# A two-layer transformer kernel: the shared expert's weight preparation moved to other places, and the last additions and sums put in another order

## The chip, the cores and the metric

The program runs on one core of a Trainium2 chip. Five engines work beside one another: TensorE (PE) for matrix products, VectorE (DVE), ScalarE (ACT), GpSimd (POOL) and SyncE (SP), the last of which here only issues DMAs. The metric is the device time of one execution in microseconds (us), lower is better.

## The reference

One sequence of 1024 tokens with 512 features goes through two layers. Layer 0 has an attention between the heads of each token and a feed-forward part; layer 1 has a windowed causal attention (32 heads of 16, window 128) and a mixture of experts. After each part comes a residual sum and a layer norm. What the change touches is the border between the last two parts, and the end of the last one:

```python
x = _layernorm(x + _L1_attn_ref(x, Wq, Wk, Wv, Wo))
x = _layernorm(x + _L1_ffn_ref(x, gate_w, w_gate_up, w_down, shared_w_gate_up, shared_w_down))

# _L1_ffn_ref
gu_s = x2 @ shared_w_gate_up.T
g_s, u_s = jnp.split(gu_s, 2, axis=-1)
shared_out = jax.nn.silu(g_s) * u_s @ shared_w_down.T      # the shared expert, inner size 512
...                                                        # softmax over 16 logits, the best 2, combine weights
moe_out = jnp.einsum('eth,te->th', out_e, combine)         # routed experts, inner size 128
return moe_out + shared_out
```

## The kernel before

Everything is staged by hand: each engine has a program written out in its own order, and semaphores tie them together. Tokens are in T = 8 tiles of 128; G = 4 tiles are a group. Float32 weights that need precision are kept as two halves, a high part (a copy rounded to the matmul format, made by ACT) and a low part (what is left, made by DVE with one subtraction); a product of two such operands takes three matmuls.

**The attention of layer 1** runs as a loop over i from -1 to 7 with eight steps s in each. In iteration i, PE multiplies the row scores of tile i + 1 (`row_scores`, L582), from which DVE takes the row maxima (`row_maxima`, L1205), the key scores of tile i (`key_scores`, L595), whose exponentials ACT writes and POOL masks (L1860, L1863), and the weighing of the values (`weigh`, L610). The contexts of tile i - 1 are turned through the one-bank ring U (`context_rows`, L555, divided by DVE in `context_divided`, L1174), then the output projection and the residual sum follow. The rotated queries and keys take a way through memory: SP writes them out (`relay_rows`, L881, three DMAs for the keys and three for the queries of a tile), and POOL reads them back in stacked form (`stack_rows`, L1846, one DMA of 1024 KB for the keys, one for the queries). The row maxima go the same kind of way inside the core's memory (`stack_maxima`, L1852, two small DMAs for each half of the heads); `key_scores` of steps 0 and 4 wait for them.

**The shared expert's weights** come in SE = 4 pieces of 128 x 1536 values. `load_shared` (SP, L869) loads piece e into one of two buffers; `shared_high` (ACT) makes its high part, `shared_low` (DVE) its low part, and the semaphore `we_split` counts the low parts. `load_shared(2)` waits for the first low part and `load_shared(3)` for the second, since they take the same two buffers. The first buffer lies over the one from which SP's DMAs write out the last queries.

**The experts.** ITEMS lists 39 pieces of work: the four pieces of the shared expert for token group 0, the first for group 1, 31 blocks of routed tokens, and the three last pieces for group 1. PE does `up(k)` (two products of 12 matmuls for a shared piece, L343), ACT the silu, DVE the product with the second half and its split (L938, L1455, L938, which releases `act_ready`), and PE one item later `down(k - 1)` (L761), which adds to the four PSUM banks `acc`. POOL gathers the routed rows of the tokens, two DMAs a tile (`tile_gathered`, L1903). For tiles 0 to 3, DVE adds them to X with their weights (`combine`, L1418, two operations a tile); for tiles 4 to 7, PE adds them to `acc` by diagonal matrices (`add_routed`, L807, two products of 128x512 a tile, each of which has two rows in the trace). Then each tile's sum is added to X (`collect`, L938), the statistics are taken (`last_stats`: L965 and L966 for each tile, the square root on ACT, L1432 and L1433), ACT normalises, and SP stores the tile. `last_stats` runs for tiles 0 to 3, then 4 and 5, then 6 and 7.

At the end PE does `up(38)`, `down(37)`, the four `add_routed`, `down(38)`. DVE does the product of item 37, the four `combine`, `last_stats` of tiles 0 to 3, and then the product of item 38.

## Time and profile before

| what | value |
| --- | --- |
| median of 3 runs | 688.42 us (683.43 to 688.62) |
| the profiled execution | 688.42 us, of which the span is 686.7 us |
| PE busy | 596.6 us (87%) |
| DVE busy | 398.3 us (58%) |
| ACT busy | 271.0 us (39%) |
| POOL busy | 221.8 us (32%) |

The shares are of the span. 1.7 us lie around the span. The attention of layer 1 with its output projection ends at about 481 us, the choice of the experts and the first shared pieces go on to about 541 us, the routed blocks to about 643 us, and the rest is the end of the shared expert with the last sums.

### The profile page before, as it was taken

Reading aid. Unit: us, or ns where it says so; the run is one execution under the profiler, and the core shown is the slowest. Engines: PE = TensorE matmul, PEld = TensorE weight load, DVE = VectorE, ACT = ScalarE, POOL = GpSimd, SP = SyncE. Lnnn points to the kernel's source line nnn. Section 1 sums busy time; section 2 is a strip of 40 time slices with the busy share of each in tenths; the row PEclk is TensorE's granted clock in tenths of the full one; section 3 lists DMA queues with packets and bytes.
Section 4 is the critical chain, followed back from the end, with each engine's and each line's share of the span. In section 5 each row is a group of like instructions: output and inputs, shape, how many; then the busy total and the mean of one; then the engine's idle time right before and its main releaser. Section 6 shows DMA issues by size and latency. Waiting matters only on the chain.

```text
span 686.7 us, 13474 instructions
## 1 busy us (share of the span) xinstructions
PE 596.6 (87%) x5125; PEld 470.7 (69%) x5125; DVE 398.3 (58%) x1142; ACT 271.0 (39%) x433; POOL 221.8 (32%) x313
## 2 busy tenths in 40 slices
PE   2998999767898977999999997978799999999894
PEld 1987986656677655776777766755477788788672
DVE  3414643797775767878778787622676243232265
ACT  5155118347744334344353444536410223222205
POOL 5001434264500015544464445451002132231270
PEclk9999999989999988899999999766999999999998
DMA  9100110262134626153361426022115499999373
GB/s 307 68 0 20 48 45 20 63 196 88 40 84 153 215 62 216 42 178 101 118 212 54 171 98 224 4 88 79 50 40 187 156 358 389 389 415 367 118 194 131
DMA packets 45680, 99.41 MB, mean 145 GB/s; under 512 B 11760, under 2 KB 18032, under 8 KB 43440
## 3 DMA queue, kind: packets, MB, share of 16 engines
q1 hardware_dynamic: 27280, 56.70, 22.9%
q0 software_dynamic: 12720, 31.61, 14.6%
q10 hardware_dynamic: 5616, 10.23, 4.1%
q8 instruction: 42, 0.69, 0.4%
q14 instruction: 22, 0.18, 0.1%
HBM read 67.96 MB, written 25.95 MB: 137 GB/s over the span
## 4 chain that ended last, share of the span: by engine, by line
PE 57%; DVE 14%; ACT 11%; DMA 9%; issue 5%; POOL 1%; SPq 1%; ACTq 0%; DVEq 0%
PE bank L343 15%; PE bank L524 11%; PE bank L379 9%; DMA slots_out<-FP 6%; DVE FP L938 5%; ACT FP L1499 4%; PE bank L610 4%; PE bank L595 3%; PE bank L582 3%; PE bank L761 2%; DVE kraw L1205 2%; PE bank L390 2%; ACT W L1499 1%; ACT XR L1499 1%; ACT X L1499 1%
## 5 line engine op out<-in xcount | busy, mean ns | idle before, releaser
L1499 ACT ACTIVATE FP<-bank 128x512 f32<-128x512 f32 (+1 forms) x244 | 138.7, 611 | 289.8 <-PE bank L595 98.8
L1205 DVE CUSTOM_DVE_ANT_0 kraw<-bank,maskb 128x256 bf16<-128x256 f32 (+1 forms) x256 | 88.4, 400 | 33.0 <-PE bank L582 33.0
L524 PE MATMUL bank<-W,XR 128*128 128x512 f32 x348 | 100.6, 432 | 1.6 <-DVE XR L938 1.5
L343 PE MATMUL bank<-FP 128*128 128x128 f32 x558 | 89.0, 312 | 2.4 <-ACT FP L1499 2.4
L379 PE MATMUL bank<-W,XR 128*128 128x512 f32 x288 | 76.2, 414 | 5.2 <-DVE W L938 5.2
L524 PEld LDWEIGHTS bank<-W,XR 128*128 128x128 f32 x348 | 67.0, 204 | 16.4 <-DVE XR L938 2.0
L379 PEld LDWEIGHTS bank<-W,XR 128*128 128x128 f32 x288 | 63.6, 271 | 11.1 <-DVE W L938 5.6
L1894 POOL DMA_INDIRECT FP<-slots_in,index x31 | 29.8, 963 | 125.8 <-PE bank L726 65.8
L1860 POOL TENSOR_SCALAR_AFFINE_SELECT FP<-FP 128x512 f32<-128x512 f32 x64 | 39.7, 644 | 91.6 <-ACT FP L1499 91.6
L343 PEld LDWEIGHTS bank<-FP 128*128 128x128 f32 x558 | 65.6, 192 | 4.9 <-issue 2.9
L938 DVE TENSOR_TENSOR FP<-FP,bank 128x128 f32<-128x128 f32 (+1 forms) x39 | 14.4, 369 | 64.8 <-ACT FP L1499 48.8
L343 PE MATMUL bank<-RP,W 128*128 128x512 f32 x192 | 45.8, 394 | 3.5 <-DVE FP L938 3.5
L1863 POOL TENSOR_SCALAR_AFFINE_SELECT FP<-FP 128x512 f32<-128x512 f32 x56 | 38.9, 719 | 24.2 <-ACT FP L1499 24.2
L343 PEld LDWEIGHTS bank<-RP,W 128*128 128x128 f32 x192 | 35.7, 188 | 12.0 <-issue 1.9
L1820 POOL DMA_DIRECT2D RPF<-FP x64 | 31.7, 502 | 34.8 <-PE bank L415 23.3
L1444 DVE COPY FP<-bank 128x512 f32<-128x512 f32 x31 | 21.4, 691 | 30.0 <-PE bank L726 30.0
L938 DVE TENSOR_TENSOR XR<-bank,XR 128x512 fp32r<-128x512 f32 x27 | 21.3, 805 | 30.2 <-ACT XR L1499 30.2
L610 PE MATMUL bank<-FP 128*17 128x128 f32 x960 | 36.8, 302 | 1.8 <-ACT FP L1499 1.6
L610 PEld LDWEIGHTS bank<-FP 128*17 128x17 f32 x960 | 26.1, 106 | 12.5 <-issue 5.8
L582 PE MATMUL bank<-RP,QS 64*128 64x256 f32 x160 | 21.9, 353 | 11.2 <-DVE hmax L1205 9.6
L595 PE MATMUL bank<-QS,RP 64*128 64x128 f32 x320 | 26.1, 285 | 4.3 <-ACT FP L1499 2.3
L595 PEld LDWEIGHTS bank<-QS,RP 64*128 64x128 f32 x320 | 23.8, 207 | 7.1 <-ACT FP L1499 3.0
(179 smaller groups left out, 960.5 us busy)
## 6 DMA issues: line engine op xcount, KB each, us to landing
FP<-in_experts_dram SPq DMA_DIRECT2D x31, 768.0 KB
slots_out<-QS SPq DMA_DIRECT2D x48, 256.0 KB, 3.0
RP<-slots_out POOLq DMA_DIRECT2D x8, 1024.0 KB, 5.3
slots_out<-FP ACTq DMA_DIRECT2D x31, 256.0 KB
QS<-slots_out POOLq DMA_DIRECT2D x5, 1024.0 KB, 6.8
XR<-slots_out POOLq DMA_DIRECT2D x3, 1024.0 KB, 6.0
FP<-in_shared_dram SPq DMA_DIRECT2D x4, 768.0 KB, 4.3
RPF<-FP POOLq DMA_DIRECT2D x64, 34.0 KB, 2.0
```

What stands on the lines that cost most here:

```text
L343: mm = nc.tensor.matmul(bank, lhs, rhs, start=(n == 0), stop=(n == len(terms) - 1))
L379: mm = nc.tensor.matmul(b[:, :], *terms[m], start=(m == 0), stop=(m == 3 * DC - 1))
L524: mm = nc.tensor.matmul(b[:, :], *terms[n], start=(n == 0), stop=(n == len(terms) - 1))
L582: mm = nc.tensor.matmul(both[a][:, m, :], qS[i % 3][half(a, KS), pr, :], kS[half(a, KS), slots, pr, :], start=True, stop=True)
L595: mm = nc.tensor.matmul(both[a][:, m * P:(m + 1) * P], kS[half(a, KS), (i - w) % 4, pr, :], qS[i % 3][half(a, KS), pr, :], start=True, sto ...
L610: mm = nc.tensor.matmul(weighing[32 * q:32 * q + HD + 1, (h // 4 % 4) * P:(h // 4 % 4 + 1) * P], vaug[:, (i - w) % 4, head(h), :], PT[hg % ...
L938: return nc.vector.tensor_tensor(o, a, b, op)
L1205: ins = nc.vector.tensor_tensor_reduce(masked[:, 2 * (f % 2) + m, 0:n], b[:, m, :], maskb[:, m0:m0 + n], 1.0, -BIG, ALU.add, ALU.max, hmax ...
L1499: return nc.scalar.activation(o, i, func, **kw)
L1820: nc.gpsimd.dma_start(vdiag[k % 3][32 * g:32 * g + 32, 272 * g:272 * g + 272].rearrange("p (s d) -> p s d", s=CH), vT[32 * g:32 * g + 32, ...
L1860: ins = nc.gpsimd.affine_select(out=pt, in_=pt, compare_op=ALU.is_ge, fill=0.0, base=0, pattern=[[0, 4], [1, P]], channel_multiplier=-1)
L1863: ins = nc.gpsimd.affine_select(out=pt, in_=pt, compare_op=ALU.is_ge, fill=0.0, base=-1, pattern=[[0, 4], [-1, P]], channel_multiplier=1)
```

## The change

It moves four things and renames one semaphore.

1. SP: the first two `load_shared` no longer wait until POOL has read the last queries back (`stack_in`), only until SP's own last writes have landed (`parts_out[0]`).
2. DVE: `shared_low(0)` and `shared_low(1)`, before at steps 2 and 5 of iteration 7, now run together at the end of iteration 6.
3. ACT: `shared_high(2)`, before at step 7 of iteration 7, now at step 2.
4. At the end PE does `add_routed` of tiles 4 and 5, then `down(38)`, then `add_routed` of tiles 6 and 7, which now close the sums of their banks; DVE does the product of item 38 before `combine(3)` and `last_stats` of tiles 0 to 3.

```diff
@@ -240,7 +240,7 @@
         xt_high = sem("xt_high")
         silu_done = sem("silu_done")
         diagonals_ready = sem("diagonals_ready")
-        sum_closed = sem("sum_closed")
+        routed_added = sem("routed_added")
         combined = sem("combined")
         XBank = Ring(banks[0:1], sem("xtbank_full"), sem("xtbank_free"))
         YBank = Ring(banks[1:2], sem("ybank_full"), sem("ybank_free"))
@@ -756,14 +756,13 @@
                     (_, dh), (_, dl) = halves(e)
                     hi, lo = (ah[:, k % 2, a, :] for a in range(2))
                     for j in range(G):
-                        closed = e == SE - 1
+                        closed = e == SE - 1 and (g == 0 or j < G - 2)
                         for n, (l, r) in enumerate(((hi, dh), (hi, dl), (lo, dh))):
                             mm = nc.tensor.matmul(acc[j][:, :], l[:, j * P:(j + 1) * P], r,
                                                   start=(e == 0 and n == 0), stop=(closed and n == 2))
                         if g == 1 and closed:
-                            mm.then_inc(sum_closed, 1)
-                    if not (g == 1 and closed):
-                        mm.then_inc(down_done, 1)
+                            mm.then_inc(routed_added, 1)
+                    mm.then_inc(down_done, 1)
                 else:
                     b = ITEMS[k][1]
                     A.drained(pe, ("up", k, 0))
@@ -800,16 +799,20 @@
                 if following == ("block", 0):
                     turn(0)
 
-            def add_routed(t):
+            def add_routed(t, closed):
                 pe.wait_ge(tile_gathered[t], 16 * TOP)
                 pe.wait_ge(diagonals_ready, TOP * G)
                 for k in range(TOP):
                     mm = nc.tensor.matmul(acc[t - G][:, :], diagonal[:, TOP * (t - G) + k, :], gathered[:, (TOP * t + k) % YG, :],
-                                          start=False, stop=False)
-
-            for t in range(G, T):
-                add_routed(t)
+                                          start=False, stop=(closed and k == TOP - 1))
+                if closed:
+                    mm.then_inc(routed_added, 1)
+
+            add_routed(G, False)
+            add_routed(G + 1, False)
             down(len(ITEMS) - 1)
+            add_routed(T - 2, True)
+            add_routed(T - 1, True)
 
 
         @block.sync
@@ -893,7 +896,7 @@
                     sp.wait_ge(stack_in[0][1], 16)
                     load_raw(3, ao)
             sp.wait_ge(rotated, 2 * T)
-            sp.wait_ge(stack_in[0][(T - 1) % 2], 16 * (T // 2))
+            sp.wait_ge(parts_out[0], 48 * T)
             load_shared(0)
             load_shared(1)
             sp.dma_start(gates.rearrange("p (c e) -> p c e", c=DC), gate.rearrange("(c p) e -> p c e", p=P)).then_inc(gate_in, 16)
@@ -1288,8 +1291,6 @@
                         low_dense(("x2", 2), xa[2][1], xa[2][0])
                     if s == 3 and 2 <= t < T:
                         parts_low(t, 0)
-                    if i == T - 1 and s in (2, 5):
-                        shared_low(s // 3)
                     if s == 4 and d >= 0:
                         low_dense(("co", d), ca[1], ca[0])
                     if i == -1 and s in (2, 4, 5, 6):
@@ -1304,6 +1305,9 @@
                         maxima_split(r, 1)
                     if s == 7 and d >= 0:
                         add_output(R, d)
+                if i == T - 2:
+                    shared_low(0)
+                    shared_low(1)
             context_divided(V, T - 1, 0)
             context_divided(V, T - 1, 1)
             rates(slice(0, T - 1), 5)
@@ -1418,19 +1422,6 @@
                     nc.vector.scalar_tensor_tensor(X[:, t, :], gathered[:, (TOP * t + k) % YG, :], share[:, k, t:t + 1], X[:, t, :],
                                                    ALU.mult, ALU.add).then_inc(combined, 1)
                     v.wait_ge(combined, TOP * t + k + 1)
-
-            def last_stats(tiles, batch):
...
 
             nshared = 0
             for k, item in enumerate(ITEMS):
@@ -1480,12 +1471,26 @@
                     combine(0)
                     combine(1)
                     combine(2)
+                elif k == len(ITEMS) - 1:
                     combine(3)
-                    last_stats(range(0, G), 7)
-
+
+            def last_stats(tiles, batch):
...
+
+            last_stats(range(0, G), 7)
             for a in range(G, T, 2):
                 for t in (a, a + 1):
-                    v.wait_ge(sum_closed, t - G + 1)
+                    v.wait_ge(routed_added, t - G + 1)
                     collect([t], [banks[4 + t - G]])
                 v.wait_ge(x_summed, a + 2)
                 last_stats(range(a, a + 2), 8 + (a - G) // 2)
@@ -1714,7 +1719,7 @@
                         high_dense(("x2", t + 1), x2T[t + 1][:, 0])
                     if i == T - 2 and step in (2, 5):
                         shared_high(step // 3)
-                    if i == T - 1 and step == 7:
+                    if i == T - 1 and step == 2:
                         shared_high(2)
             context_out(T - 1, 1)
             def high_x3(t):
```

`last_stats` itself is the same; it is only defined later. How the rows of the engines stand:

**DVE, where iteration 6 passes into 7.** Before: X is the residual sum of the tile before, `hsum` the division of the contexts of tile 6, QS the maxima of tile 7, W a low part.

```order
L938 TENSOR_TENSOR X<-X,bank 128x512
L965 BN_STATS st<-X 128x6
L966 BN_AGGR mv<-st 128x2
L1174 RECIPROCAL hsum<-bank 128x16
L938 TENSOR_TENSOR FP<-bank,hsum 128x4x32 x2
...
L1219 CAST QS<-bank 32x128
L938 TENSOR_TENSOR W<-FP,W 128x1536
L938 TENSOR_TENSOR XR<-bank,XR 128x512
L938 TENSOR_TENSOR W<-FP,W 128x1536
```

The same place with the change:

```order
L941 TENSOR_TENSOR X<-X,bank 128x512
L968 BN_STATS st<-X 128x6
L969 BN_AGGR mv<-st 128x2
L941 TENSOR_TENSOR W<-FP,W 128x1536 x2
L1177 RECIPROCAL hsum<-bank 128x16
L941 TENSOR_TENSOR FP<-bank,hsum 128x4x32 x2
...
L1222 CAST QS<-bank 32x128
L941 TENSOR_TENSOR XR<-bank,XR 128x512
```

Both low parts now stand ahead of the division of tile 6's first contexts.

**PE, its last rows.** Before, from `up(38)` on:

```order
L343 MATMUL bank<-RP,W 128x512 x24
L761 MATMUL bank<-W,XR 128x512 x12
L807 MATMUL bank<-FP 128x512 x8
L761 MATMUL bank<-W,XR 128x512 x12
L82 UNCONDITIONAL_BRANCH
```

With the change:

```order
L343 MATMUL bank<-RP,W 128x512 x24
L761 MATMUL bank<-W,XR 128x512 x12
L806 MATMUL bank<-FP 128x512 x4
L761 MATMUL bank<-W,XR 128x512 x12
L806 MATMUL bank<-FP 128x512 x4
```

`down(38)` now stands between the second and the third tile of `add_routed`.

**DVE, after the product of item 37.** Before: eight operations of `combine`, the statistics of four tiles, and then the product of item 38.

```order
L1418 SCALAR_TENSOR_TENSOR X<-FP,share,X 128x512 x8
L965 BN_STATS st<-X 128x6
L966 BN_AGGR mv<-st 128x2
...
L1432 RECIPROCAL rstd<-std 128x4
L1433 SCALAR_TENSOR_TENSOR offset<-mv,rstd 128x4
L938 TENSOR_TENSOR FP<-FP,bank 128x512
L1455 CAST XR<-FP 128x512
L938 TENSOR_TENSOR XR<-FP,XR 128x512
L938 TENSOR_TENSOR X<-X,bank 128x512 x2
```

With the change:

```order
L1422 SCALAR_TENSOR_TENSOR X<-FP,share,X 128x512 x6
L941 TENSOR_TENSOR FP<-FP,bank 128x512
L1446 CAST XR<-FP 128x512
L941 TENSOR_TENSOR XR<-FP,XR 128x512
L1422 SCALAR_TENSOR_TENSOR X<-FP,share,X 128x512 x2
L968 BN_STATS st<-X 128x6
L969 BN_AGGR mv<-st 128x2
...
L1487 RECIPROCAL rstd<-std 128x4
L1488 SCALAR_TENSOR_TENSOR offset<-mv,rstd 128x4
L941 TENSOR_TENSOR X<-X,bank 128x512 x2
```

The product of item 38 has moved ahead of two operations of `combine` and of the whole `last_stats` of tiles 0 to 3.

## Rows read from the trace of the kernel before

**Rows 1.** Timeline, SP: start, duration, queue, line, operation, target<-source, count

```profile
403.03 6.75 SPq L881 DMA_DIRECT2D slots_out<-QS  x6
419.05 0.86 SPq L869 DMA_DIRECT2D FP<-in_shared_dram  x2
...
450.44 10.27 SPq L869 DMA_DIRECT2D FP<-in_shared_dram  x2
```

**Rows 2.** Windows: PE, PEld, DVE, ACT, POOL busy; granted clock, DMA share, GB/s

```profile
413.00:415.00 2.00, 2.00 (x36) 1.63 (x28) 0.98 (x5) 0.53 (x2) 0.28 (x1) 1.00 1.05 414
...
417.00:419.00 2.00, 1.85 (x43) 1.18 (x45) 1.93 (x7) 0.62 (x2) 1.74 (x3) 1.00 0.47 144
```

**Rows 3.** DMA issues: target<-source, queue, count, KB each, median us to landing

```profile
slots_out<-QS SPq DMA_DIRECT2D x48, 256.0 KB, 3.0
...
QS<-slots_out POOLq DMA_DIRECT2D x5, 1024.0 KB, 6.8
FP<-in_shared_dram SPq DMA_DIRECT2D x4, 768.0 KB, 4.3
...
XR<-QS POOLq DMA_DIRECT2D x12, 8.0 KB, 2.3
```

**Rows 4.** Timeline, POOL's reading back of the last queries, then PE's row scores on them

```profile
412.70 0.58 POOL L1846 DMA_DIRECT2D QS<-slots_out  x1
...
419.80 0.50 PE L582 MATMUL bank<-RP,QS 64*128 64x256 f32 x4
```

**Rows 5.** Timeline, DVE, iterations 6 to 7

```profile
445.25 0.26 DVE L1174 RECIPROCAL hsum<-bank 128x16 f32<-128x16 f32 x1 [0.55 <-PE bank L555]
...
448.68 1.74 DVE L938 TENSOR_TENSOR W<-FP,W 128x1536 fp32r<-128x1536 f32 x1
```

**Rows 6.** Timeline, PE, the turned contexts and key scores of iteration 7

```profile
446.54 0.65 PE L555 MATMUL bank<-ident,FP 128*128 128x128 f32 x4
...
455.10 1.11 PE L595 MATMUL bank<-QS,RP 64*128 64x128 f32 x8 [1.79 <-DMA QS<-QS]
```

**Rows 7.** The chain that ended last, the maxima's transfer: start, us, what

```profile
452.02 3.03 DMA QS<-QS
```

**Rows 8.** Timeline, ACT: high parts of pieces 0 and 2, last silus, square root, normalising

```profile
427.00 1.49 ACT L1499 ACTIVATE W<-FP 128x1536 fp32r<-128x1536 f32 x1
...
467.75 1.49 ACT L1499 ACTIVATE W<-FP 128x1536 fp32r<-128x1536 f32 x1
...
669.64 0.60 ACT L1499 ACTIVATE FP<-bank 128x512 f32<-128x512 f32 x1 [16.19 <-remote]
...
682.71 1.52 ACT L1499 ACTIVATE X<-X,offset,rstd 128x512 f32<-128x512 f32 x2 [0.43 <-DVE offset L1433]
```

**Rows 9.** Timeline, PE, from the product of item 38 to its end

```profile
658.09 5.60 PE L343 MATMUL bank<-RP,W 128*128 128x512 f32 x24
...
666.25 1.45 PE L807 MATMUL bank<-FP 128*128 128x512 f32 x3
668.22 6.11 PE L807 MATMUL bank<-FP 128*128 128x512 f32 x13 [0.51 <-issue]
674.20 3.00 PE L761 MATMUL bank<-W,XR 128*128 128x512 f32 x12
```

**Rows 10.** Timeline, DVE, from combining to the last sums

```profile
657.88 6.26 DVE L1418 SCALAR_TENSOR_TENSOR X<-FP,share,X 128x512 f32<-128x512 f32 x8
...
667.28 0.18 DVE L966 BATCH_NORM_AGGREGATE mv<-st 128x2 f32<-128x6 f32 x1
...
672.27 0.69 DVE L938 TENSOR_TENSOR FP<-FP,bank 128x512 f32<-128x512 f32 x1
...
673.45 0.69 DVE L938 TENSOR_TENSOR XR<-FP,XR 128x512 fp32r<-128x512 f32 x1
675.19 1.37 DVE L938 TENSOR_TENSOR X<-X,bank 128x512 f32<-128x512 f32 x2 [1.05 <-PE bank L761]
...
681.77 0.18 DVE L966 BATCH_NORM_AGGREGATE mv<-st 128x2 f32<-128x6 f32 x1
```

More of the change, by code:

```diff
@@ L1420, in combine @@
                     v.wait_ge(combined, TOP * t + k + 1)
-            def last_stats(tiles, batch):
-                for t in tiles:
-                    ins = stats(t)
-                    if t < tiles[-1]:
-                        ins.then_inc(dve, 1)
-                        steps[0] += 1
-                ins.then_inc(stats_ready, 1)
-                v.wait_ge(std_ready, batch + 1)
-                q = slice(tiles[0], tiles[-1] + 1)
-                own(nc.vector.reciprocal(rstd[:, q], std[:, q]))
-                nc.vector.scalar_tensor_tensor(offset[:, q], mv[:, q, 0], -1.0, rstd[:, q], ALU.mult, ALU.mult).then_inc(offset_ready, 1)
             nshared = 0
@@ L1482, in _ @@
                     combine(2)
+                elif k == len(ITEMS) - 1:
                     combine(3)
-                    last_stats(range(0, G), 7)
+            def last_stats(tiles, batch):
+                for t in tiles:
+                    ins = stats(t)
+                    if t < tiles[-1]:
+                        ins.then_inc(dve, 1)
+                        steps[0] += 1
+                ins.then_inc(stats_ready, 1)
+                v.wait_ge(std_ready, batch + 1)
+                q = slice(tiles[0], tiles[-1] + 1)
+                own(nc.vector.reciprocal(rstd[:, q], std[:, q]))
+                nc.vector.scalar_tensor_tensor(offset[:, q], mv[:, q, 0], -1.0, rstd[:, q], ALU.mult, ALU.mult).then_inc(offset_ready, 1)
+            last_stats(range(0, G), 7)
             for a in range(G, T, 2):
                 for t in (a, a + 1):
-                    v.wait_ge(sum_closed, t - G + 1)
+                    v.wait_ge(routed_added, t - G + 1)
                     collect([t], [banks[4 + t - G]])
```

## The prediction, made before the change was run

> **What bounds the kernel now.** I read the chain of waits first, to see on which engine each stretch ends, then the timelines of the two places that the change touches, and last the DMA windows there. PE carries most of the chain, but not by itself at these two places. In the last iterations of the attention the work goes round PE, ACT, POOL, DVE and small DMAs, and whatever is put into that round delays everything behind it: the choice of the experts, their weights and their blocks all start from its end. At the very end PE works without a gap until its last sum is closed [rows 9], and then DVE and ACT close the program with sums, statistics and normalising [rows 8, 10]. So an edit in the attention costs its full delay, and an edit at the end gains what it takes off the tail behind PE.
>
> **SP: the earlier loads.** SP issued its last write of the queries by 409.8 and such a write takes 3.0 to land, so the new wait ends by about 412.5; before, the loads went out at 419.05 [rows 1, 3]. The 6.5 us are not wanted by anyone: the high part of piece 0 is made at 427.00, far behind the landing of a load that takes 4.3, and its ACT stands behind the same exponentials as before [rows 3, 8]. What they meet is the reading back of the queries, issued at 412.70 and landed when SP went on at 419.05; PE takes its result at 419.80, so that transfer has 0.75 us to spare [rows 1, 4]. The DMA engines are full at 413 to 415 (share 1.05) and half empty only from 417 on (0.47) [rows 2]. The two loads are 1.57 MB, at 414 GB/s 3.8 us of all engines [rows 2, 3]. Lower bound of the delay: 0, if the queries, which are first in, are served first. Upper bound: 3.8 less 0.75, 3.05 us, if the loads go first or the two queues share evenly from the start, since the queries have about as much left. A load's own data need 1.9 of its 4.3 us, so its first data come up to 2.4 after the issue; if they come that late, even sharing leaves 3.0 of delay, 2.25 net. I take 2.4, near the sharing case, because nothing in the rows shows one queue held back for another.
>
> The row here is a DMA share of 1.05 with one queue alone at work [rows 2], so a second queue can only take from the first. The Trainium skill, page DMA: Bandwidth & Descriptors, section Queues, rings and completion order, says that each DMA engine goes round its queues packet by packet. By that rule the early loads take about every second turn and the delay is 2.25 to 3.05 us; by first come, first served it would be 0. No row of the kernel before shows two such queues side by side.
>
> **DVE: the low parts of pieces 0 and 1.** One costs 1.74 [rows 5]. Before, the first one ran at 448.68, when DVE had nothing else, and the second in a similar gap. Now both stand before the division of tile 6's first contexts. DVE is free 0.55 before 445.25, at 444.70 [rows 5], and both high parts are long made, so the two end at 448.1 and the division starts 2.9 late. PE cannot turn the second half of the contexts before that, since ring U has one bank. It turned it at 446.54, half a microsecond after the division ended (445.25 + 0.78 = 446.03), held by key scores that do not move, so 0.5 is absorbed and 2.4 passes on [rows 5, 6]. Behind that stand the maxima of tile 7, the key scores of step 2, their exponentials, POOL's mask, and the DMAs of the maxima, on which PE waits 1.79 at 455.10 [rows 6]. That DMA took 3.03, beside the load of piece 2, issued at 450.44; one in quiet takes 2.3 [rows 1, 3, 7]. With the change the loads of pieces 2 and 3 go out at about 446.5 and 448.2 and have landed before the maxima go (about 453.9), so 0.7 to 0.8 comes back. Net 1.6 us (bounds: 0.9, if 0.7 more is absorbed, and 2.9, if nothing is).
>
> **What this buys later: nothing.** Piece 2's high part moves from 467.75 [rows 8] to about 452.6, between two pairs of exponentials; its load has landed by then, and the exponentials behind it are late by some 0.3 us where PE waits for the maxima anyway. Piece 2's low part still stands behind the turned x of tiles 6 and 7, and the high part of piece 3 needs the slot of the output weights, so no part is ready earlier. 0 us; if piece 2's load were late, ACT would hold the exponentials up to 1 us.
>
> **The end.** PE has the same work: 658.09 to 677.20 without a gap that matters [rows 9]. Now `down(38)` comes after half of the routed products. They take 8.1 us in all (666.25 to 674.33), so it could start at about 670.6 in place of 674.20. It needs item 38 from DVE. If the silu comes when its input is there, the second half of the product is done at 663.7; DVE has finished six of eight additions by 662.6 (0.78 each), and the product and its split take 1.87 (672.27 to 674.14), so `act_ready` is at 665.6 and PE never waits [rows 9, 10]. Then two additions (1.6), four statistics (664.14 to 667.46, 3.3) and the way over ACT (681.95 to 682.71, 0.76) end at 671.2 [rows 8, 10]. The banks of tiles 4 and 5 close at 671.3 and 672.0, so their sums and statistics are done by about 675.1, under PE's last rows; before, they only started at 675.19. The last bank closes at 677.2, as before, but then only one sum (0.69), two statistics (1.65) and 0.76 remain: ACT starts its last normalising at 680.3 in place of 682.71. Gain 2.4 us.
>
> **Sum.** 688.4 (the profiled execution, which is also the median: 686.7 span and 1.7 around it) + 2.4 + 1.6 - 2.4 = 690.0.
>
> **Rival 1: the silu of item 38 is late again, and the kernel is slower.** Before, this silu ran at 669.64, after 16.19 us of idleness that the trace ascribes to nothing in the program, though its input was complete at about 660.9 by PE's rows [rows 8, 9]. Before, that was harmless: `act_ready` at 674.14 met PE at 674.20. In the new order it isn't: `act_ready` comes at 670.24 + 1.87 = 672.1, PE stands for 1.5 us, and DVE has two additions, four statistics and the way over ACT still in front of the sums: 672.1 + 1.6 + 3.3 + 0.76 = 677.8, where the first sums before began at 675.19. The end comes 2.6 later instead of 2.4 earlier: 688.4 + 4.0 + 2.6 = 695.0. It decides from a silu at about 667 on (no gain), and before 665 the gain is whole. For it speaks the row; against it, that no other silu in this trace waits so, and that DVE, which was busy from 657.88 to 667.46 without a pause, is now idle from 662.6.
>
> **Rival 2: the early loads cost nothing.** The reading back is served first, and the 2.4 fall away: 687.6. For it speaks that its requests are issued at the same moment or first; against it the full engines.
>
> **Rival 3: both delays vanish in slack that I don't see,** and only the end counts: 688.4 - 2.4 = 686.0. Against it: the waits on the round of the last iterations are short, tenths of a microsecond, except those that I have named.
>
> **How the numbers follow.** Forecast 0.45, its own range 688.5 to 692; rival 1 0.30; rival 2 0.13; rival 3 0.12. Runs of the kernel before lie between 683.43 and 688.62, so any case can read up to 5 us low. The range reaches from rival 3 a little lowered, 684.5, to rival 1 with the upper end of the loads' cost, 695.8. About 1% (6.9 us) is what can be told from no change: that is below 681.5 or above 695.3. Faster by that: only rivals 2 and 3 with a low reading, 0.07. Slower: half of rival 1 and a tail of the forecast in which the loads go first and the division's delay passes whole, 0.22. Within 1%: 0.71.
>
> **What would show it.** SP's loads at about 412 to 413, the reading back landed at 421 to 423 and PE waiting for it before the row scores of iteration 6; two low parts in a row on DVE ahead of the division, PE's wait before the second turning, and a DMA of the maxima back near 2.3; at the end `down(38)` between the routed products, one sum after PE's last row, and the silu of item 38 near 661 (forecast) or 669 (rival 1). I am wrong if the reading back lands as before, if a later stage swallows the 4 us (the stretch of the routed blocks, where the DMAs are full, is the first suspect), or if PE's granted clock in the last iterations falls for longer because PE stands.

## The result: slower, and where the time went

The changed kernel took 696.64 us (median of 4, 696.41 to 696.86) where the kernel before took 686.55 (4 runs, 683.43 to 688.62) on the same chip: ratio 1.0155, 95% interval 1.0118 to 1.0193. Measured again later with more runs it was 694.73 against 688.85, ratio 1.0094 (1.0058 to 1.0130). So it is slower by 1 to 1.5%, 6 to 10 us; forecast were 690.0 and a range up to 695.8. Ratios here and below are those of the fast executions of both kernels, so they need not be the quotient of two medians, and of the profiled executions only e5's is a slow one (696.14 us).

The profiled execution of the changed kernel took 697.87 us, its span is 696.1, 9.4 more than before. The same instructions of the two traces, laid side by side, tell where the 9.4 come in:

| place | changed less before |
|---|---|
| up to 418 us, code that the change doesn't touch | +3.0 |
| first key scores of iteration 6, behind the early loads | +7.1 |
| key scores of iteration 7 (454.32), ahead of the wait for the low parts | +8.4 |
| key scores of iteration 7 (465.48), behind the low parts | +10.4 |
| last turned contexts of iteration 7 | +7.3 |
| first product of item 38 | +7.6 |
| last normalising | +9.45 |

The first 3.0 are no effect of the change: in the profiles of this study, all with the same code up to there, that stretch ends anywhere from 416.7 to 422.5. The loads bring about 4. A further 1.3 comes in iteration 6 behind them, where the granted clock is 0.71 on the mean and was 0.80 before. The low parts bring 2, then 3 go again within 15 us, and the end brings 2 where a gain was forecast. Line numbers have moved (`tt` is now L941, the rows of POOL L1851 and on, ACT L1504).

**The loads.** SP's timeline of the changed kernel, then POOL's, both around the reading back:

```profile
406.05 6.32 SPq L884 DMA_DIRECT2D slots_out<-QS  x6
414.23 1.00 SPq L872 DMA_DIRECT2D FP<-in_shared_dram  x2
415.27 0.65 SPq L902 DMA_DIRECT2D FP<-in_gate_dram  x1
415.96 0.63 SPq L903 DMA_DIRECT2D FP<-in_table_dram  x1
```

```profile
415.71 0.58 POOL L1851 DMA_DIRECT2D QS<-slots_out  x1
...
419.33 1.18 POOL L1857 DMA_DIRECT2D XR<-QS  x2
```

SP issues the loads 1.5 ahead of the reading back of the queries, where before they stood 6.35 behind it [rows 1, 4]. The forecast had them 0.2 ahead: it gave the last write 3.0 us to land, and here SP went on 1.9 after that write's issue. In the windows (columns as in [rows 2]) the DMA engines are then full up to 425, at 0.47 before from 417 on [rows 2], and TensorE has a window without a matmul:

```profile
417.00:419.00 2.00, 1.88 (x18) 1.31 (x18) 1.47 (x8) 1.52 (x3) 0.84 (x2) 1.00 1.03 401
...
423.00:425.00 2.00, 0.00 (x0) 0.00 (x0) 0.50 (x2) 0.53 (x1) 0.00 (x0) 1.00 1.10 352
```

PE's timeline shows the same gap ahead of the row scores (L582), for which before the queries had landed in time [rows 4]:

```profile
420.60 2.27 PE L610 MATMUL bank<-FP 128*17 128x128 f32 x64
426.14 0.80 PE L582 MATMUL bank<-RP,QS 64*128 64x256 f32 x4 [3.27 <-issue]
426.72 1.12 PE L595 MATMUL bank<-XR,RP 64*128 64x128 f32 x8
```

The idle time is put down to "issue", to nothing; it is the landing of the queries, 10.3 us behind their issue and not 6.3. The scores also meet the half clock (granted 0.69 at 425 to 427, and 0.50 from 427 on), so that they take 0.80 and 1.12 for 0.50 and 0.56, and 3.3 of waiting became 4.1 of delay.

**The low parts.** DVE's and PE's timelines, the last iterations:

```profile
452.99 3.83 DVE L941 TENSOR_TENSOR W<-FP,W 128x1536 fp32r<-128x1536 f32 x2
456.75 0.24 DVE L1177 RECIPROCAL hsum<-bank 128x16 f32<-128x16 f32 x1
```

```profile
454.32 0.66 PE L595 MATMUL bank<-QS,RP 64*128 64x128 f32 x8 [0.74 <-ACT FP L1504]
457.66 1.09 PE L555 MATMUL bank<-ident,FP 128*128 128x128 f32 x4 [2.67 <-DVE FP L941]
...
463.50 1.91 PE L610 MATMUL bank<-FP 128*17 128x128 f32 x32
465.48 1.12 PE L595 MATMUL bank<-QS,RP 64*128 64x128 f32 x8
```

As forecast the two low parts stand before the division (3.83, not 3.48) and PE waits 2.67 for it. As forecast too, the wait of 1.79 for the maxima's DMA [rows 6] is gone.

**The end.** PE, ACT and DVE of the changed kernel:

```profile
665.66 5.60 PE L343 MATMUL bank<-RP,W 128*128 128x512 f32 x24
671.10 2.89 PE L761 MATMUL bank<-W,XR 128*128 128x512 f32 x12
673.83 3.60 PE L806 MATMUL bank<-FP 128*128 128x512 f32 x8
679.35 3.00 PE L761 MATMUL bank<-W,XR 128*128 128x512 f32 x12 [1.92 <-DVE XR L941]
682.18 3.60 PE L806 MATMUL bank<-FP 128*128 128x512 f32 x8
```

```profile
660.42 0.60 ACT L1504 ACTIVATE FP<-bank 128x512 f32<-128x512 f32 x1 [6.10 <-issue]
674.31 0.60 ACT L1504 ACTIVATE FP<-bank 128x512 f32<-128x512 f32 x1 [13.29 <-remote]
...
692.16 1.52 ACT L1504 ACTIVATE X<-X,offset,rstd 128x512 f32<-128x512 f32 x2 [0.43 <-DVE offset L1488]
```

```profile
665.45 4.69 DVE L1422 SCALAR_TENSOR_TENSOR X<-FP,share,X 128x512 f32<-128x512 f32 x6
677.42 0.69 DVE L941 TENSOR_TENSOR FP<-FP,bank 128x512 f32<-128x512 f32 x1 [7.28 <-remote]
...
684.73 1.28 DVE L941 TENSOR_TENSOR X<-X,bank 128x512 f32<-128x512 f32 x2
```

The order is the new one, and the silu of item 38 is late: 674.31, 8.65 behind the first matmul of the item, though by PE's rows its half of the product is there after 2.9. DVE's product starts another 2.5 behind the silu's end, though by PE's rows its half is there after 5.6, so the second completion is late too. DVE stands 7.28, PE 1.92 for the product, and the sums of tiles 4 and 5 come at 684.73, after PE has nearly ended. Where a wait is put down to "remote", the profile names no instruction of the program as its end. From the first matmul of item 38 to the last normalising it is 26.5 us (692.16 - 665.66), before 24.6 (682.71 - 658.09) [rows 8, 9]. That is rival 1, with 1.9 in place of its 2.6.

### The profile page after: what moved, and what is told of

Its sections match the earlier page's. It is cut to its first block, busy times and chain, and to the rows that moved or that the text cites. A ratio compares the mean times of both kernels' runs of the same rounds, so it can differ in the third digit from the quotient of the medians.

```text
span 696.1 us, 13473 instructions
## 1 busy us (share of the span) xinstructions
PE 600.8 (86%) x5125; PEld 473.8 (68%) x5125; DVE 399.0 (57%) x1142; ACT 270.8 (39%) x433; POOL 222.0 (32%) x313
## 3 DMA queue, kind: packets, MB, share of 16 engines
q1 hardware_dynamic: 27280, 56.70, 22.3%
## 4 chain that ended last, share of the span: by engine, by line
PE 53%; DVE 16%; ACT 11%; DMA 9%; issue 8%; POOL 1%; another core or an unknown queue 1%; SPq 1%; ACTq 0%; DVEq 0%
PE bank L343 13%; PE bank L524 10%; PE bank L379 9%; DMA slots_out<-FP 7%; ACT FP L1504 5%; DVE FP L941 5%; PE bank L610 4%; PE bank L582 3%; PE bank L595 3%; DVE kraw L1208 2%; DVE XR L941 2%; PE bank L402 2%; PE bank L555 2%; PE bank L390 2%; ACT XR L1504 1%
## 5 line engine op out<-in xcount | busy, mean ns | idle before, releaser
L1504 ACT ACTIVATE FP<-bank 128x512 f32<-128x512 f32 (+1 forms) x244 | 138.6, 611 | 292.6 <-PE bank L595 104.9
L941 DVE TENSOR_TENSOR FP<-FP,bank 128x128 f32<-128x128 f32 (+1 forms) x39 | 14.4, 369 | 70.9 <-ACT FP L1504 47.7
L941 DVE TENSOR_TENSOR XR<-bank,XR 128x512 fp32r<-128x512 f32 x27 | 21.5, 809 | 31.3 <-ACT XR L1504 31.2
L610 PE MATMUL bank<-FP 128*17 128x128 f32 x960 | 36.5, 300 | 2.0 <-ACT FP L1504 1.8
L582 PE MATMUL bank<-RP,QS 64*128 64x256 f32 x160 | 23.2, 370 | 13.2 <-DVE hmax L1208 9.0
L610 PEld LDWEIGHTS bank<-FP 128*17 128x17 f32 x960 | 25.8, 105 | 12.0 <-issue 6.0
L582 PEld LDWEIGHTS bank<-RP,QS 64*128 64x128 f32 x160 | 14.4, 217 | 24.4 <-issue 14.8
L595 PE MATMUL bank<-QS,RP 64*128 64x128 f32 x320 | 26.0, 284 | 3.6 <-ACT FP L1504 2.5
```

Of the source, the lines that this page charges most:

```text
L582: mm = nc.tensor.matmul(both[a][:, m, :], qS[i % 3][half(a, KS), pr, :], kS[half(a, KS), slots, pr, :], start=True, stop=True)
L595: mm = nc.tensor.matmul(both[a][:, m * P:(m + 1) * P], kS[half(a, KS), (i - w) % 4, pr, :], qS[i % 3][half(a, KS), pr, :], start=True, sto ...
L610: mm = nc.tensor.matmul(weighing[32 * q:32 * q + HD + 1, (h // 4 % 4) * P:(h // 4 % 4 + 1) * P], vaug[:, (i - w) % 4, head(h), :], PT[hg % ...
L941: return nc.vector.tensor_tensor(o, a, b, op)
L1504: return nc.scalar.activation(o, i, func, **kw)
```

## The experiments

Each time is the median of the kernel, with its ratio to the kernel before on the same chip and the 95% interval. Two numbers are read from every profile. The **loads' distance** is from PE's 64 mask matmuls (L610) to its first key scores of iteration 6 (L595), 2.56 before, 6.12 in the changed kernel. The **end's distance** is from the first matmul of item 38 to the last normalising, with the silu's start on the same scale. Each is read from one profiled execution of a kernel; where several kernels have the same code at a place, all of them are taken together. The changed place of `shared_high(2)` (part 3) is in the changed kernel, e4 and what is built on them, but not in e2 and e14; no kernel has it alone.

### The three parts alone

**e1_early_loads**, the kernel before with

```diff
-            sp.wait_ge(stack_in[0][(T - 1) % 2], 16 * (T // 2))
+            sp.wait_ge(parts_out[0], 48 * T)
```

> The kernel before with the first part of the change alone: the loads of pieces 0 and 1 wait for the landed writes and not for the reading back. Theory 1 (they share the DMA engines with the reading back of the queries, and PE waits for that): PE stands 3 to 4 us before the row scores of iteration 6, the reading back lands 4 to 5 us later than in the kernel before, and the whole is 3.5 to 5 us slower. Rival (the transfer is served first, and the difference at this place comes from elsewhere): PE does not stand there, within 1 us of before.

693.18 us, 1.0071 (1.0040 to 1.0102). PE's timeline:

```profile
419.42 2.28 PE L610 MATMUL bank<-FP 128*17 128x128 f32 x64
423.81 0.50 PE L582 MATMUL bank<-RP,QS 64*128 64x256 f32 x4 [2.10 <-issue]
425.46 0.77 PE L595 MATMUL bank<-XR,RP 64*128 64x128 f32 x8 [1.14 <-DMA XR<-QS]
```

The distance is 6.04. PE waits twice: 2.10 for the queries, then 1.14 for the small transfer of the maxima (8 KB), which goes through the same full engines. The prediction had not counted the second.

**e2_low_parts**, the kernel before with

```diff
-                    if i == T - 1 and s in (2, 5):
-                        shared_low(s // 3)
...
+                if i == T - 2:
+                    shared_low(0)
+                    shared_low(1)
```

> The kernel before with the second part alone: low parts 0 and 1 on DVE at the end of iteration 6. Theory 1: the division of tile 6's contexts starts 2.9 us late, 2.4 pass on to PE, 0.7 to 1.2 come back from a quieter DMA of the maxima: 1.2 to 2.4 us slower. Rival (nothing comes back, or the granted clock of PE falls for longer): 3 to 5 us slower. Rival (PE is not held there): no difference.

688.52 us, 1.0003 (0.9963 to 1.0043): no loss to be seen, but the interval is 2.8 us to either side and does not exclude the 1.6 of the forecast. PE's wait is there:

```profile
449.08 0.66 PE L595 MATMUL bank<-QS,RP 64*128 64x128 f32 x8 [0.74 <-ACT FP L1500]
452.41 1.09 PE L555 MATMUL bank<-ident,FP 128*128 128x128 f32 x4 [2.67 <-DVE FP L938]
...
460.23 1.12 PE L595 MATMUL bank<-QS,RP 64*128 64x128 f32 x8
...
474.62 0.66 PE L555 MATMUL bank<-ident,FP 128*128 128x128 f32 x4 [0.72 <-ACT FP L1500]
```

From 449.08 to 460.23 it is 11.15 against 9.15 before (445.95 to 455.10): 2.0 lost, with the maxima's 1.79 already taken off. This is firm: the same stretch is 10.7 to 11.2 in all twelve profiles with the low parts at the new place (mean 11.04) and 9.0 to 9.2 in the six others (9.09). From 460.23 to 474.62 it is 14.39 against 17.89 before (455.10 to 472.99): 3.5 won back. There PE works nearly without a gap, and it is the clock that differs. The windows of the kernel before, then those of this one, at the same place:

```profile
464.00:470.00 6.00, 6.00 (x44) 3.96 (x47) 1.18 (x2) 3.83 (x6) 2.45 (x4) 0.50 0.01 2
```

```profile
464.00:470.00 6.00, 5.80 (x56) 3.93 (x56) 0.00 (x0) 2.45 (x5) 2.25 (x4) 0.72 0.01 3
470.00:476.00 6.00, 4.56 (x80) 3.14 (x78) 2.91 (x9) 4.46 (x6) 1.41 (x3) 1.00 0.00 0
```

PE's granted clock is at its lower level (0.50 of full, 1.2 GHz) from about 450 in both. It is back at 2.4 GHz at 467.3 here and at 470.8 before, while PE's work there came 5 later. So 7.1 us of that work (460.23 to 467.3) ran at the half clock here, 15.7 before (455.10 to 470.8).

This second half is not the low parts' own. The later stretch is either long (17.9 to 18.1) or short (14.4 to 15.1). It is long in all three profiles without early loads and without moved low parts (before, e3, e11). It is short in 12 of the 15 with either or both, e1 and e13 among them, where the low parts are at their old place (14.47 and 14.73; granted clock of e1 0.75, against 0.56 before), and long in e6, e8 and e15. So a delay ahead of the stretch mostly shortens it, whatever made the delay.

**e3_end_only**, the kernel before with the change's new end order and nothing else.

> The kernel before with the fourth part alone: the order of the last products, sums and statistics. Theory 1 (the silu and the product of item 38 come late in most executions, whatever the rest of the program does): silu at 667 or later on the time line of the kernel before, 1.5 to 4 us slower. Rival (the lateness belongs to what the other parts move; by itself the order gains): silu near 661, PE does not wait for item 38, 2.4 us faster.

693.14 us, 1.0034 (0.9999 to 1.0070). Silu at 12.45 and last normalising at 27.97. No gain, and by the profile a loss.

**e4_no_early_loads**, the changed kernel with the old wait of SP.

> The changed kernel without its first part: the loads wait for the reading back again. Theory 1: what remains is the cost of the low parts and of the end, 3 to 6 us over the kernel before, and 3.5 to 5 us less than the changed kernel's 10. Rival (the parts' costs do not add, since the routed blocks swallow an early delay): about the same 8 to 10 us as the changed kernel.

690.67 us, 1.0024 (0.9996 to 1.0052). The distance of the loads is back at 2.55; silu at 10.86, end at 26.60.

### Half of the loads

**e5_one_load**, the kernel before with

```diff
+            sp.wait_ge(parts_out[0], 48 * T)
+            load_shared(0)
             sp.wait_ge(stack_in[0][(T - 1) % 2], 16 * (T // 2))
-            load_shared(0)
             load_shared(1)
```

> The kernel before, with one of SyncE's two early weight loads (half of the bytes) at the place that the change gives them and the second left where it was, behind the stack of queries of tile 7. With both at the new place the first scores of iteration 6 started 3.2 us late. Theory (the read-back and the loads share the DMA engines packet by packet, so the delay goes with the bytes put ahead): the same matmuls start 1 to 2 us late, and the second load still lands in time; whole 0 to 0.5% slower. Rival (the delay is a matter of order: a load of any size ahead of the read-back costs the same): 3 us late again.

691.29 us, 0.9993 (0.9947 to 1.0039).

```profile
422.48 2.28 PE L610 MATMUL bank<-FP 128*17 128x128 f32 x64
426.84 0.50 PE L582 MATMUL bank<-RP,QS 64*128 64x256 f32 x4 [2.08 <-issue]
427.20 0.66 PE L595 MATMUL bank<-XR,RP 64*128 64x128 f32 x8
```

The distance is 4.72. Without early loads it is 2.55 to 2.84 in nine profiles (mean 2.65), with both 5.03 to 7.28 in eight (6.04, 6.12, 5.31, 6.25, 5.03, 7.28, 6.22 and 6.19 in e1, changed, e13, e14, e12, e6, e7 and e8: mean 6.06). One load costs 2.1, two cost 3.4, and with two the small transfer is sometimes late as well. The DMA view has the read-back's time from issue to landing: 6.9 us on the mean without early loads, 9.2 with one, 9.9 with both (9.2 to 11.5). An estimate from even turns at 414 GB/s [rows 2, 3]: 786 KB put ahead add 1.9, and two loads at most the read-back's own 1 MB, 2.5. So the means and the times (0.9993 with one load, 1.0071 with both in e1) speak for the bytes. But e5 is one profile inside the scatter of the eight: its row scores stand 4.36 behind the mask matmuls, e1's with both loads 4.39. A share of the delay that goes with the order alone is not excluded.

### Why the silu is late

**e6_gathers_late**, the changed kernel with, on GpSimd ahead of the gathers,

```diff
+            A.filled(p, ("up", len(ITEMS) - 1, 1))
             for t in range(T):
```

> The changed kernel, with GpSimd's 16 indirect gathers held back until both parts of the last item's up projection are full. Theory (the last item's SiLU is late because TensorE's matmuls and the posts behind them are held up while the gathers are running): SiLU starts within 4 us of the first matmul of that item, against 8.65 in the changed kernel; the gathers then run later, so that the whole is slower by some 5 to 10 us. Rival (SiLU is late for another reason on TensorE or in the queue of ScalarE): SiLU again starts 8 us or more behind the first matmul.

710.82 us, 1.0266 (1.0193 to 1.0340), only 4 runs. ACT's timeline, the item's first matmul being at 666.49:

```profile
669.41 0.60 ACT L1504 ACTIVATE FP<-bank 128x512 f32<-128x512 f32 x1 [7.56 <-PE bank L343]
```

Silu at 2.92, at once. The end waits for the gathers and is 14 later.

**e7_small_combine**, the changed kernel with VectorE's additions of gathered rows one column wide:

```diff
-                    nc.vector.scalar_tensor_tensor(X[:, t, :], gathered[:, (TOP * t + k) % YG, :], share[:, k, t:t + 1], X[:, t, :],
+                    nc.vector.scalar_tensor_tensor(X[:, t, 0:1], gathered[:, (TOP * t + k) % YG, 0:1], share[:, k, t:t + 1], X[:, t, 0:1],
```

> The changed kernel, where VectorE's 16 (8 are run: 2 for each of tiles 0 to 3) additions of gathered rows take one column in place of 512, so the output of tiles 0 to 3 is not the reference's. Theory (the gathers hold up the posts): SiLU of the last item is late as before, 8 us or more behind the first matmul of the item, and the end comes earlier only by the few us of VectorE's work that is left out, 0 to 4 us. Rival (VectorE's burst beside them holds up the product and TensorE's bank): SiLU within 4 us of the first matmul.

699.87 us, 1.0105 (1.0022 to 1.0189), only 4 runs. PE, then ACT:

```profile
666.79 5.60 PE L343 MATMUL bank<-RP,W 128*128 128x512 f32 x24
672.23 1.30 PE L761 MATMUL bank<-W,XR 128*128 128x512 f32 x5
674.00 0.40 PE L761 MATMUL bank<-W,XR 128*128 128x512 f32 x1 [0.47 <-issue]
...
```

```profile
678.30 0.60 ACT L1504 ACTIVATE FP<-bank 128x512 f32<-128x512 f32 x1 [16.14 <-remote]
```

Silu at 11.5 with DVE quiet: its burst is not the cause. PE's own matmuls falter here too, with gaps ascribed to nothing.

**e8_half_gathers**, the changed kernel without the gathers of tiles 4 to 7; the additions on TensorE wait for and take the rows of tiles 0 to 3 (`t - G` in `add_routed`):

```diff
-            for t in range(T):
+            for t in range(G):
```

> The changed kernel without the 8 gathers of tiles 4 to 7: their additions on TensorE take the rows gathered for tiles 0 to 3, so the output of tiles 4 to 7 is not the reference's. Theory (the gathers hold up the posts): the burst is over some 8 us earlier, and SiLU of the last item starts 3 to 6 us behind the first matmul of that item; the end comes 5 to 8 us earlier. Rival (the lateness has nothing to do with the number of gathers): SiLU 8 us or more behind the first matmul.

692.28 us, 1.0045 (1.0011 to 1.0080). First matmul 665.18; ACT:

```profile
668.10 0.60 ACT L1504 ACTIVATE FP<-bank 128x512 f32<-128x512 f32 x1 [7.56 <-PE bank L343]
...
686.38 1.52 ACT L1504 ACTIVATE X<-X,offset,rstd 128x512 f32<-128x512 f32 x2 [0.43 <-DVE offset L1488]
```

Silu at 2.92, and the releaser is now named. The end's distance is 21.2. With e6 this shows the cause: when the gathers do not run beside item 38, its completions are on time, and no other work of that stretch was changed in e6. It does not show that a few gathers would do no harm. The windows of the DMA engines, the changed kernel's and then e8's, have the traffic of the gathers in the last but one column:

```profile
674.00:677.00 3.00, 3.00 (x8) 1.16 (x7) 0.00 (x0) 1.88 (x2) 0.95 (x1) 1.00 0.73 225
677.00:680.00 3.00, 1.08 (x4) 0.57 (x4) 2.48 (x5) 0.00 (x0) 0.00 (x0) 1.00 0.04 16
```

```profile
665.00:667.00 2.00, 2.00 (x11) 1.65 (x10) 1.93 (x4) 0.00 (x0) 0.00 (x0) 1.00 0.65 215
667.00:669.00 2.00, 2.00 (x10) 1.69 (x9) 1.89 (x4) 0.88 (x2) 0.00 (x0) 1.00 0.00 0
```

In the changed kernel the traffic runs to about 677, and DVE gets the second half of the product at 677.42. In e8 the last gather is issued at 663.81, ahead of the item's first matmul, and its traffic is over before the first completion is due at 668.

### Letting the end have its gain

Three kernels hold back only part of the gathers (`t == T - 2` in e9 and e11, `t == G` in e10):

```diff
             for t in range(T):
+                if t == T - 2:
+                    A.filled(p, ("up", len(ITEMS) - 1, 1))
```

**e9_hold_two_tiles**, on e4's kernel.

> The changed kernel with the early weight loads put back to their old place (688.5 us of span, SiLU of the last item 10.87 us behind its first matmul) and with GpSimd's gathers of tiles 6 and 7 (4 of 16) held back until both parts of the last item's up projection are full. Theory (the lateness needs a long run of gathers, since with 8 of them SiLU came at 2.92): SiLU at 3 us, product and the last down projection done 3 to 4 us earlier, the last tile's rows landed 2 us later than now; the last normalisation 22 to 24 us behind the item's first matmul, against 26.6; whole 0.2 to 0.6% faster than the kernel before. Rival (12 gathers are as bad as 16): SiLU at 6 us or later and the held gathers later still; whole 0.5 to 1% slower.

691.43 us, 1.0036 (1.0002 to 1.0069). **e10_hold_four_tiles**, the same with four tiles.

> The same with the gathers of tiles 4 to 7 (8 of 16) held back. Theory: SiLU at 2.9 us as with 8 gathers in all, but the last tile's rows land 7 us later than now, so the end waits for them: last normalisation 26 to 29 us behind the first matmul, whole within 0.5% of the kernel before. Rival (the end waits for the last item's product and not for gathers): last normalisation at 23 us.

690.92 us, 1.0053 (1.0018 to 1.0087). **e11_end_and_hold**, on e3's kernel.

> The kernel before with the new end order alone and the gathers of tiles 6 and 7 held back as above. Theory: SiLU at 3 us and last normalisation at 22 to 24 us, against 24.6 in the kernel before; whole 0 to 0.4% faster than the kernel before. Rival as for the hold of two tiles: SiLU at 6 us or later, whole 0.3 to 1% slower.

689.59 us, 1.0014 (0.9978 to 1.0050). In the profiles the silu is at 6.5, 2.92 and 6.81, and the last normalising at 22.0, 25.4 and 22.3, as forecast in e9 and e11 and a little early in e10. For e9, whose item begins at 660.28, ACT's rows are

```profile
666.77 0.60 ACT L1504 ACTIVATE FP<-bank 128x512 f32<-128x512 f32 x1 [11.14 <-PE bank L343]
...
682.31 1.52 ACT L1504 ACTIVATE X<-X,offset,rstd 128x512 f32<-128x512 f32 x2 [0.43 <-DVE offset L1488]
```

The silu is at 6.5 and not at 3, so 12 gathers still hold it somewhat. In e10, as in e8, the first eight are issued and landed before item 38's first completion is due (the last issue is 2.3 ahead of its first matmul). But the times did not follow: 4.6 us won in the profile, and e9 read no faster than e4. None of the three reads faster than the kernel before, as two of them were forecast to.

### The whole again, and pairs

**e12_again** is the changed kernel once more, **e13_loads_and_end** is e3 with e1's edit, **e14_loads_and_low** is e2 with e1's edit.

> The changed kernel as it is, measured with more runs. Theory (the parts add up): 1.0% slower than the kernel before, between 0.7 and 1.3%. Rival (together they cost more than each alone): 1.5% or more again. In the profile the first scores of iteration 6 are again 3 us late and SiLU of the last item again 6 us or more behind its first matmul.

> The kernel before with the early loads and the new end order, the low parts left where they were. If the parts add up: 0.7 + 0.3 = 1.0% slower. If the loads cost more together with the low parts than alone: this one stays at 1.0% while the whole is above it by over 0.4%.

> The kernel before with the early loads and the low parts at the end of iteration 6, the end order left as it was. If the parts add up: 0.7 + 0.0 = 0.7% slower. If loads and low parts cost more together: 1.2% or more.

694.73 us, 1.0094 (1.0058 to 1.0130); 694.26, 1.0076 (1.0048 to 1.0105); 692.56, 1.0055 (1.0024 to 1.0085). The loads cost 0.71% alone, 0.42% beside the end order (1.0076 less e3's 1.0034) and 0.52% beside the low parts (1.0055 less e2's 1.0003): 3 to 5 us. The end costs 0.34% alone, 0.05 beside the loads, 0.39 beside both others. The low parts cost 0.03 alone, 0.18 beside both others (with part 3) and -0.16 beside the loads. Taken from e4 and its repetition e15, the loads cost 0.70 or 0.12% beside both others, so single differences scatter. Alone the parts add up to 1.08%, a little over e12's 0.94%, so the times need no interaction. The profiles hint at one. From the first of the mask matmuls (L610) that open the loads' distance to the first matmul of item 38 it is 240.4 us in the three with neither loads nor low parts, 241.4 in the two with both loads alone, 239.2 in the six with the low parts alone and 245.0 in the six with both; single profiles of one group lie up to 4.3 apart.

**e15_no_loads_again** and **e16_hold_again** repeat e4 and e9 as partners.

> The changed kernel with the loads at their old place, as it was run before, as the partner of the next run: 0.2% slower than the kernel before again (0 to 0.5%).

> The same with the gathers of tiles 6 and 7 held back, as it was run before. If SiLU of the last item is as late in the timed runs as in the profiled ones: 0.5% or more faster than its partner, so 0.3% faster than the kernel before or better. If most of that lateness is not in the timed runs, or the time is given back elsewhere: within 0.2% of its partner, or slower.

691.78 us, 1.0082 (1.0051 to 1.0113), and 685.98, 1.0008 (0.9981 to 1.0034). Now the pair is 0.74% apart, 5.1 us, and the profile too has 26.4 and 21.3 at the end. This is the only pair whose partners were measured together on one chip. With the first pair (-0.12%) and with e3 and e11 (0.20%) the mean is 0.27%, about a third of what the profiles show. Three kernels measured twice moved by 0.3 to 0.6% (1.0155 and 1.0094, 1.0024 and 1.0082, 1.0036 and 1.0008), the first two by more than their intervals say. So a gain of the held gathers is likely, its size open.

e15 also tells which completion counts. The item's first matmul is at 662.27, and ACT's rows, then DVE's, are

```profile
668.70 0.60 ACT L1504 ACTIVATE FP<-bank 128x512 f32<-128x512 f32 x1 [11.07 <-PE bank L343]
...
688.64 1.52 ACT L1504 ACTIVATE X<-X,offset,rstd 128x512 f32<-128x512 f32 x2 [0.43 <-DVE offset L1488]
```

```profile
673.90 0.69 DVE L941 TENSOR_TENSOR FP<-FP,bank 128x512 f32<-128x512 f32 x1 [7.15 <-remote]
```

The silu is at 6.43, as early as e9's, and yet the end is at 26.37: DVE's product waits until 11.6 for the second completion. In all six profiles of the new order with gathers and additions as they are (changed, e3, e4, e12, e13, e15) the product starts at 11.6 to 13.3 and the last normalising 14.7 behind it; in e9, e11 and e16 the product starts at 6.5 to 7.6, again with 14.7 to 14.8 to the end. No kernel tried beats the one before: e16 is level with it.

## Why the prediction was wrong, step by step

**The early loads: right mechanism, too small.** Loads at 414, read-back late, PE waiting before the row scores: all there. The term was 2.4, under a bound of 3.05. At the row scores the delay is 2.6 on the mean of eight profiles, at the key scores behind them 3.4 (2.4 to 4.6), and the times give 3 to 5 us. Two things were left out. SP's issues of `gate` (32 KB) and `table` (155.5 KB) went along with the loads, and the maxima's 8 KB transfer, next in line behind the read-back, met the same full engines and added up to 1.5 of PE's wait. I had stopped at the first victim of the traffic. One load cost 2.1 us and two 3.4, which speaks for sharing and excludes rival 2. The Trainium skill, page DMA: Bandwidth & Descriptors, section Queues, rings and completion order, has each engine go round its queues packet by packet. These traces agree with it: the read-back took 3.0 us longer beside two loads. Behind the key scores the half clock added more, 1.1 on the mean of the six profiles with loads and low parts: what the prediction had named as a sign of being wrong, a granted clock that falls for longer, came in part.

**The low parts: right where I looked, wrong beyond.** 2.9 late and 2.4 passed on were forecast, and PE waits 2.67; 0.7 to 0.8 back from the maxima was forecast, and the whole wait of 1.79 went. Net at the key scores 2.0 (1.5 in e4) for 1.6. But in e2 3.5 came back in the next 14 us, since the delay moved PE's work out of a stretch at 1.2 GHz into one at 2.4. With the loads at their old place the whole term reads about 0 or less (1.0003 in time, -1.2 us on the mean of six profiles). Beside the loads the profiles do not show it (245.0 at item 38 against 241.4), as there the loads alone have already shortened that stretch; the times show no such cost (e14 reads 0.16% below e1). I had named the clock as a danger and not as a refund.

**The end: the step that failed.** The forecast took the silu to come when its input was there. It did so in none of the profiles with all gathers in their place: the silu starts 6.4 to 12.6 us behind the item's first matmul in all twelve, and at 2.9 in e6, e8 and e10. The row that said so was in the trace (16.19 of idleness before that silu [rows 8]), and I gave it 0.30 on the ground that no other silu did it and that DVE would be idle earlier. The first ground holds for silus ahead of or early in the run of gathers; the second looked to the wrong engine (e7). By the profiles the last normalising comes 27.3 us behind item 38's first matmul in the new order (26.50, 27.97, 26.60, 28.03, 28.05, 26.37) and 25.0 in the old (24.62, 24.02, 26.98, 26.08, 23.46): +2.2 us, where rival 1 had +2.6 and the forecast -2.4. When both completions come early and the last rows too, as in e8, e9, e11 and e16, the new order ends at 21.2 to 22.3, where the forecast had 22.2, so its working of the order itself was sound. What failed in it is the start of the product: 5.6 us behind the item's first matmul by the forecast, 11.6 to 13.3 by the runs. Rival 1 had the late silu but let the product follow at once, and its statement that the gain is whole with a silu before 665 (6.9) fails in e15, where the silu comes at 6.43 and the product at 11.6.

**The sum.** By the six profiles with loads and low parts against the three with neither, 3.6 are lost at the loads, 1.1 by the clock behind them and 2.1 at the low parts, and 2.1 come back in the last stretch of the attention: 4.7, of which 4.6 are left at item 38. With 2.2 at the end that is 6.8 us in place of 1.6, in accord with e12 (+0.94%, 6.5 us). The first comparison read 10.1 us; by the repetition and the sum of the parts some 4 of these are scatter between series of runs, which the prediction's range did not allow for at its upper end. e12's 694.73 lies inside the range, but by rival 1's way and not by the forecast's.

**"Nothing later"** fits what the runs show: piece 2's high part moved (462.19 for 467.75), and its low part ran at 500.83, 38 us later. As no kernel has this move alone, its cost is argued and not measured.

## What to carry to other kernels

Moving a load forward into free time of its own queue is not free if the engines behind the queue are full: follow every transfer that is then in flight to its reader, the small ones too, and count each DMA that the queue issues behind the moved one. An unexplained wait in the profile before, harmless in its place, is the first suspect of any reordering that makes something depend on it, and each completion behind it needs its own look. And a stall ahead of a stretch at the half clock can cost less than its length, as in e2, or more, as behind the early loads: a wait in one profile is not yet a loss in time.

## What the runs showed of the hardware

Completions that TensorE posts can reach other engines long after the matmuls' recorded end (which is modelled), while GpSimd runs indirect gathers (16 here, each 0.94 to 1.27 us of GpSimd, 512 columns for 128 rows). A row of POOL's timeline of the changed kernel, from the middle of the run:

```profile
667.32 1.27 POOL L1908 DMA_INDIRECT FP<-slots_out,slots  x1 [0.30 <-issue]
```

The silu of item 37 at 660.42 comes after five gathers, 0.4 ahead of the sixth, and is on time, so gathers alone do not always delay a completion. The silu of item 38 is 3.5 to 9.7 us late with 16 gathers and 2.8 to 3.9 with 12 before the hold. It is on time in e6, e8 and e10, where no gather is issued and the DMA engines are nearly quiet when its completion is due. So the lateness is of the later part of the run; that it takes a long run is likely but not shown, as no kernel has few gathers beside item 38. Nor was it told apart whether GpSimd's issuing or the gathers' DMA traffic does it; the traffic ends as DVE's product starts (677 and 677.42). Whether the posts, the sequencer or the matmuls themselves are held was not told apart: in e7 the matmuls falter as well. It was not settled either whether it is as large in executions that are not profiled, on which the times give 0.27% on the mean for 4.6 to 5.6 us of profile.
